# A scan-and-feed-forward layer: GpSimd adds two of four states in every fourth step, TensorE sums three parts there, and the schedule is set anew

## The diff under test

In every fourth whole step (`i % 4 == 3`) GpSimd adds states 0 and 1 of the step into a new tile `pair`, and TensorE sums three parts (`pair`, state 2, state 3) instead of four. TensorE now sums a whole step at once, after its four scans, where it summed each half step. At the front `W_in` is loaded in two halves, the x half ahead of the small vectors; the negated exponential of `A_log` is made one half step before the first `silu_u` instead of at the very start of ScalarE's program; four small tiles move to memory that is used again later. All tables, banks and turns are set anew: 8 turns come before half step 0 where 16 did, and the count is at 57 instead of 52. The diff is cut to its core; of the tables only a few entries are shown.

```diff
+PAIRED = (3,)
+PAIR_LAG = 1
 PE_AT = {
-    ("XT", 0): -32, ("Y01", 0): 30, ("Y23", 0): 36, ("FX", 0): 60, ("DT01", 0): -13, ("DT23", 0): 2, ("OUT", 0): 37,
-    ("PX0", 0): -28, ("PX1", 0): -28, ("BR", 0): -14, ("PZ0", 0): 4, ("PZ1", 0): -7, ("XT", 1): 4, ("Y01", 1): 54,
+    ("XT", 0): -35, ("Y01", 0): 30, ("Y23", 0): 34, ("FX", 0): 61, ("DT01", 0): -8, ("DT23", 0): -3, ("OUT", 0): 37,
+    ("PX0", 0): -32, ("PX1", 0): -34, ("BR", 0): -18, ("PZ0", 0): 2, ("PZ1", 0): -11, ("XT", 1): 6, ("Y01", 1): 55,
...
-TURN_AT = ((-20, -19, -19), (-19, -18, -18), (-18, -17, -17), (-17, -16, -16), (-16, -15, -15), (-15, -14, -14),
-           (-14, -13, -13), (-12, -11, -11), (-11, -10, -10), (-9, -8, -8), (-8, -7, -7), (-6, -5, -5), (-5, -4, -4),
-           (-3, -2, -2), (-2, -1, -1), (-1, 0, 0), (0, 1, 1), (1, 2, 2), (4, 5, 5), (5, 6, 6), (7, 8, 8), (8, 9, 9),
...
+TURN_AT = ((-30, -23, -23), (-29, -23, -23), (-27, -23, -23), (-8, -5, -5), (-7, -5, -5), (-3, -2, -2), (-2, -1, -1),
+           (-1, 0, 0), (0, 1, 1), (2, 3, 3), (3, 4, 4), (5, 6, 6), (6, 7, 7), (7, 8, 8), (8, 9, 9), (10, 11, 11),
...
-COUNT_AT = (52, 53, 54)
+COUNT_AT = (57, 58, 59)
...
+A_AT = ACT_AT["SILU_U", 0] - 1
...
+        pair = sb("pair", [P, T])
...
             sp.dma_start(x_tok[:, 0], x[0, 0:T, :].rearrange("(c p) d -> p c d", p=P)).then_inc(x_loaded[0], 16)
+            w_in_dram = m_in["W_in"].rearrange("(k p) n -> p k n", p=P)
+            sp.dma_start(w_in[:, :, 0:DI], w_in_dram[:, :, 0:DI]).then_inc(w_x_in, 16)
             for (name, n), lo in zip(ROWS, at):
                 src = (f_in if name in f_in else m_in)[name].rearrange("(k p) -> k p", p=P)
                 sp.dma_start(rows[lo:lo + n, :], src).then_inc(rows_in, 16)
-            sp.dma_start(w_in[:], m_in["W_in"].rearrange("(k p) n -> p k n", p=P)).then_inc(w_in_in, 16)
...
+            sp.dma_start(w_in[:, :, DI:], w_in_dram[:, :, DI:]).then_inc(w_z_in, 16)
...
+            def add_pair(p, t):
+
+                n = 2 * p + t // (2 * STEPS)
+                _, i, _, _, _ = half_step(t % PERIOD)
+                if i // NQ >= 1 or not is_first(n):
+
+                    wait(pool, h_summed, 2 * (STEPS * n + i - NQ + 1))
+                    pool.sem_inc(pool_passed, 1)
+                pool.wait_ge(scanned, STEPS * Q * n + Q * i + 2)
+                nc.gpsimd.tensor_tensor(pair[:], h[:, i % HS, 0, :], h[:, i % HS, 1, :], ALU.add
+                                        ).then_inc(paired, 1)
...
+                    if (t - PAIR_LAG) % 2 and half_step((t - PAIR_LAG) % PERIOD)[4] in PAIRED:
+                        if has_states(p, t - PAIR_LAG):
+                            add_pair(p, t - PAIR_LAG)
...
-            act.wait_ge(small_in, 48)
             act.preload_act_table_set(EXP_LN)
-            nc.scalar.activation(a_neg[:], a_neg[:], ACT.Exp).then_inc(a_exp, 1)
-            act.wait_ge(a_exp, 1)
-            nc.scalar.activation(a_neg[:], a_neg[:], ACT.Copy, scale=-1.0).then_inc(a_ready, 1)
-            act.wait_ge(a_ready, 1)
+
+            def make_a():
+                act.wait_ge(small_in, 48)
+                nc.scalar.activation(a_neg[:], a_neg[:], ACT.Exp).then_inc(a_exp, 1)
+                act.wait_ge(a_exp, 1)
+                nc.scalar.activation(a_neg[:], a_neg[:], ACT.Copy, scale=-1.0).then_inc(a_ready, 1)
+                act.wait_ge(a_ready, 1)
+                act.sem_inc(act_passed, 1)
...
                 def add_states(p, t):
 
                     n = 2 * p + t // (2 * STEPS)
-                    _, i, second, g, _ = half_step(t % PERIOD)
-                    if i % 8 == 0 and not second:
+                    _, i, _, g, _ = half_step(t % PERIOD)
+                    if i % 8 == 0:
                         wait(pe, y_taken, 2 * n + i // 8)
-                    pe.wait_ge(scanned, STEPS * Q * n + Q * i + 2 * second + 2)
-                    for k in range(2):
+                    pe.wait_ge(scanned, STEPS * Q * n + Q * i + Q)
+                    parts = [h[:, i % HS, k, :] for k in range(Q)]
+                    if i % NQ in PAIRED:
+                        pe.wait_ge(paired, pair_count(n, i))
+                        parts[0:2] = [pair[:]]
+                    for k, part in enumerate(parts):
                         for c in range(TB):
-                            first = i % 8 == 0 and second == 0 and k == 0 and c == 0
-                            mm = nc.tensor.matmul(ysum[:, g % 2, c, :],
-                                                  h[:, i % HS, 2 * second + k, c * P:(c + 1) * P], ident[:],
-                                                  start=first, stop=(i % NQ == NQ - 1 and second == 1 and k == 1),
+                            mm = nc.tensor.matmul(ysum[:, g % 2, c, :], part[:, c * P:(c + 1) * P], ident[:],
+                                                  start=(i % 8 == 0 and k == 0 and c == 0),
+                                                  stop=(i % NQ == NQ - 1 and k == len(parts) - 1),
                                                   is_transpose=True, skip_group_check=True)
-                    mm.then_inc(h_summed, 1)
+                    mm.then_inc(h_summed, 2)
...
-                        if has_states(p, t - SUM_LAG):
+                        if (t - SUM_LAG) % 2 and has_states(p, t - SUM_LAG):
                             add_states(p, t - SUM_LAG)
```

More of the change, by code:

```diff
@@ L35 @@
 SUM_LAG = 2
+PAIRED = (3,)
+PAIR_LAG = 1
 PE_AT = {
[9 rows of a table removed]
[9 rows of a table added]
 }
 ACT_AT = {
[L48 to L62, removed]
+    ("XT", 0): -35, ("XH", 0, 0): -30, ("YSUM", 0, 0): 21, ("Z", 0, 0): 4, ("SP_IN", 0, 0): -6,
@@ new lines @@
+    ("SP_OUT", 0, 0): -5, ("XH", 0, 1): -29, ("YSUM", 0, 1): 33, ("Z", 0, 1): -7, ("SP_IN", 0, 1): 0,
+    ("SP_OUT", 0, 1): 3, ("B", 0): -15, ("ROOT", 0): 45, ("NORM", 0): 60, ("FX", 0): 64, ("XT", 1): 9,
+    ("XH", 1, 0): 10, ("YSUM", 1, 0): 53, ("Z", 1, 0): 32, ("SP_IN", 1, 0): 21, ("SP_OUT", 1, 0): 22,
+    ("XH", 1, 1): 12, ("YSUM", 1, 1): 69, ("Z", 1, 1): 26, ("SP_IN", 1, 1): 37, ("SP_OUT", 1, 1): 37, ("B", 1): 22,
+    ("ROOT", 1): 75, ("NORM", 1): 76, ("FX", 1): 79, ("GATE_HIGH", 0): 87, ("HIDDEN", 1, 0): 105,
@@ new lines @@
+    ("HIGH", 1, 0): 111, ("HIDDEN", 2, 0): 122, ("HIGH", 2, 0): 137, ("GATE_HIGH", 1): 88, ("HIGH", 1, 1): 112,
+    ("HIGH", 2, 1): 139, ("GATE_HIGH", 2): 90, ("HIDDEN", 1, 2): 108, ("HIGH", 1, 2): 114, ("HIDDEN", 2, 2): 129,
+    ("HIGH", 2, 2): 139, ("GATE_HIGH", 3): 91, ("HIGH", 1, 3): 117, ("HIGH", 2, 3): 142, ("GATE_HIGH", 4): 95,
+    ("HIDDEN", 1, 4): 116, ("HIGH", 1, 4): 118, ("HIDDEN", 2, 4): 135, ("HIGH", 2, 4): 144, ("GATE_HIGH", 5): 95,
+    ("HIGH", 1, 5): 118, ("HIGH", 2, 5): 146, ("GATE_HIGH", 6): 99, ("HIDDEN", 1, 6): 117, ("HIGH", 1, 6): 118,
@@ L63 @@
+    ("HIDDEN", 2, 6): 141, ("HIGH", 2, 6): 147, ("GATE_HIGH", 7): 100, ("HIGH", 1, 7): 118, ("HIGH", 2, 7): 147,
+    "ROOT2": 160, "NORM2": 168, ("SILU_U", 0): -23, ("SILU_Z", 0): 19, ("SILU_U", 1): 19, ("SILU_Z", 1): 37,
+    ("SILU_GATE", 0): 83, ("SILU_GATE", 1): 90, ("CURVE", 1, 0): 110, ("CURVE", 1, 1): 117, ("CURVE", 2, 0): 136,
+    ("CURVE", 2, 1): 142,
 }
 DVE_AT = {
-    ("GATE_Y", 0, 0): 29, ("CONV", 0, 0): -28, ("SOFTPLUS", 0, 0): -5, ("GATE_Y", 0, 1): 34, ("CONV", 0, 1): -26,
-    ("SOFTPLUS", 0, 1): 3, ("RESIDUAL", 0): 37, ("FX", 0): 63, ("GATE_Y", 1, 0): 55, ("CONV", 1, 0): 11,
@@ L67 @@
[L67 to L71, removed]
@@ L72 @@
-    ("HIDDEN", 2, 1): 129, ("HIDDEN", 2, 3): 131, ("HIDDEN", 2, 5): 138, ("HIDDEN", 2, 7): 140,
+    ("GATE_Y", 0, 0): 31, ("CONV", 0, 0): -29, ("SOFTPLUS", 0, 0): -4, ("GATE_Y", 0, 1): 33, ("CONV", 0, 1): -25,
+    ("SOFTPLUS", 0, 1): 3, ("RESIDUAL", 0): 37, ("FX", 0): 70, ("GATE_Y", 1, 0): 55, ("CONV", 1, 0): 10,
+    ("SOFTPLUS", 1, 0): 22, ("GATE_Y", 1, 1): 69, ("CONV", 1, 1): 11, ("SOFTPLUS", 1, 1): 36, ("RESIDUAL", 1): 73,
+    ("FX", 1): 79, ("GATE", 0): 80, ("VALUE", 0): 84, ("GATE", 1): 80, ("VALUE", 1): 85, ("GATE", 2): 80,
@@ L73 @@
+    ("VALUE", 2): 87, ("GATE", 3): 81, ("VALUE", 3): 87, ("GATE", 4): 81, ("VALUE", 4): 90, ("GATE", 5): 88,
+    ("VALUE", 5): 90, ("GATE", 6): 88, ("VALUE", 6): 90, ("GATE", 7): 88, ("VALUE", 7): 92, "OUT": 147,
+    ("HIDDEN", 1, 1): 108, ("HIDDEN", 1, 3): 105, ("HIDDEN", 1, 5): 115, ("HIDDEN", 1, 7): 115,
+    ("HIDDEN", 2, 1): 122, ("HIDDEN", 2, 3): 129, ("HIDDEN", 2, 5): 134, ("HIDDEN", 2, 7): 139,
 }
 POOL_AT = {
-    ("PAD", 0): -39, ("KEEP", 0): -25, ("DU01", 0): -1, ("DU23", 0): 5, ("ADD_B", 0): 19, ("PAD", 1): -4,
@@ L76 @@
[L76 to L79, removed]
+    ("PAD", 0): -44, ("KEEP", 0): -15, ("DU01", 0): -1, ("DU23", 0): 6, ("ADD_B", 0): 15, ("PAD", 1): 11,
+    ("KEEP", 1): 17, ("DU01", 1): 30, ("DU23", 1): 45, ("ADD_B", 1): 70, ("LOW", 0, 0): 89, ("LOW", 0, 1): 95,
@@ L80 @@
+    ("LOW", 0, 2): 97, ("LOW", 0, 3): 99, ("LOW", 1, 0): 114, ("LOW", 1, 1): 115, ("LOW", 1, 2): 119,
+    ("LOW", 1, 3): 119, ("LOW", 2, 0): 140, ("LOW", 2, 1): 142, ("LOW", 2, 2): 146, ("LOW", 2, 3): 147,
```

(38 more changed lines are left out.)

## What the kernel has to compute

```
xh, z   = split(x @ W_in + b_in)            # 256 -> 2 x 512
xh      = silu(causal_conv4(xh))            # per channel
B       = xh @ W_x[:, 16:] + b_x[16:]       # 16 per token
delta   = softplus(xh @ W_dt + b_dt)        # 512 -> 512
h[n]    = exp(delta * A[n]) * h[n] + delta * B[n] * xh     # a scan over tokens, 16 states per channel
y       = (sum over n of h[n] + D * xh) * silu(z)
x       = layernorm(x + y @ W_out + b_out)
g       = silu(x @ w1.T * w1_s) * (x @ w2.T * w2_s)        # 256 -> 1024, weights -1, 0, 1 (scaled by 8)
g       = gelu(g @ h1.T * h1_s); g = gelu(g @ h2.T * h2_s) # 1024 -> 1024
x       = layernorm(x + g @ w3.T * w3_s)
```

## The kernel as it stood

| | before |
|---|---|
| time, median of 3 runs | 2676.55 us (2674.62 to 2682.02) |
| the profiled execution's own time | 2681.6 us |
| its span in the profile | 2679.7 us |
| mean granted TensorE clock | 0.977 |
| TensorE matmul busy | 2522.4 us (94%), 13747 instructions |
| TensorE weight load busy (overlaps) | 2121.5 us (79%) |
| VectorE busy | 2198.7 us (82%) |
| ScalarE busy | 2223.7 us (83%) |
| GpSimd busy | 1984.7 us (74%), 2185 instructions |
| the 16 DMA engines, mean | 115 GB/s |

### Its profile

The page is one execution under the profiler, slowest core; times in us unless marked ns, Lnnn a source line. Parts: engine busy times, 40 slices in busy tenths (PEclk is TensorE's granted clock), DMA queues, the critical chain, the costliest instruction groups (busy, mean ns, idle before and its releaser), DMA issues.

```text
span 2679.7 us, 50136 instructions
## 1 busy us (share of the span) xinstructions
PE 2522.4 (94%) x13747; PEld 2121.5 (79%) x13747; DVE 2198.7 (82%) x3804; ACT 2223.7 (83%) x4185; POOL 1984.7 (74%) x2185
## 2 busy tenths in 40 slices
PE   5768999999999999999999999999999999999986
PEld 4656888888878888888888888888888888887775
DVE  4999888897979879798897979889797988978621
ACT  5778889898988989898898989989898998988643
POOL 2667878778887877888787878878787887878622
PEclk8889999999999999999999999999999999999988
DMA  8431323333342323333233333323333333323232
GB/s 282 140 111 67 112 93 128 105 116 112 111 135 81 127 97 118 116 115 121 84 130 100 121 118 99 125 94 131 99 117 124 99 120 99 131 99 111 94 119 87
DMA packets 110858, 307.47 MB, mean 115 GB/s; under 512 B 12916, under 2 KB 34728, under 8 KB 110504
## 3 DMA queue, kind: packets, MB, share of 16 engines
q1 hardware_dynamic: 110504, 303.45, 34.2%
HBM read 274.57 MB, written 20.45 MB: 110 GB/s over the span
## 4 chain that ended last, share of the span: by engine, by line
PE 47%; DVE 19%; ACT 16%; issue 13%; POOL 2%; DVEq 1%; DMA 1%; ACTq 0%; SPq 0%; POOLq 0%
PE bank L1094 28%; DVE h L1361 10%; PE ysum L1128 7%; ACT decay L883 5%; PE bank L1081 3%; PE bank L1007 2%; PE bank L1033 2%; PE bank L1058 2%; ACT L728 2%; DVE raw_a L1312 2%; DVE bank L1245 2%; POOL drive L665 1%; PE bank L1107 1%; PE bank L1019 1%; ACT L823 1%
## 5 line engine op out<-in xcount | busy, mean ns | idle before, releaser
L1361 DVE TENSOR_TENSOR_SCAN h<-decay,state,drive 128x256 f32<-128x256 f32 x2048 | 1377.2, 731 | 181.7 <-ACT decay L883 130.8
L665 POOL TENSOR_TENSOR drive<-b_all,du 128x512 f32<-128x512 f32 x1024 | 1303.3, 1284 | 292.8 <-DVE h L1361 277.3
L883 ACT ACTIVATE decay<-delta,a_neg 128x256 f32<-128x256 f32 x2048 | 876.6, 468 | 118.1 <-DVE h L1361 83.2
L1128 PE MATMUL ysum<-ident,h 128*128 128x128 f32 x4096 | 565.5, 275 | 43.0 <-DVE h L1361 20.6
L1128 PEld LDWEIGHTS ysum<-ident,h 128*128 128x128 f32 x4096 | 485.1, 142 | 120.2 <-DVE h L1361 33.0
L1094 PE MATMUL bank<-b_hi,ring 128*128 128x512 f32 x1024 | 414.7, 405 | 15.4 <-POOL b_lo L625 8.7
L625 POOL TENSOR_TENSOR a_lo<-raw_a,a_hi 128x1024 fp32r<-128x1024 f32 x128 | 305.4, 2387 | 165.8 <-ACT a_hi L849 146.8
L1094 PE MATMUL bank<-a_hi,ring 128*128 128x512 f32 x1024 | 409.8, 400 | 4.7 <-DVE u L1245 3.6
L1094 PE MATMUL bank<-b_lo,ring 128*128 128x512 f32 x1024 | 402.5, 393 | 0.0
L1094 PE MATMUL bank<-a_lo,ring 128*128 128x512 f32 x1024 | 401.5, 392 | 0.0
L1081 PE MATMUL bank<-fx,ring 128*128 128x512 f32 x1024 | 286.5, 413 | 12.8 <-DVE u L1245 5.6
(11 more groups left out here) (105 smaller groups left out, 3469.5 us busy)
## 6 DMA issues: line engine op xcount, KB each, us to landing
ring<-w_scratch SPq DMA_DIRECT2D x320, 512.0 KB, 3.3
b_all<-b_scratch SPq DMA_DIRECT2D x128, 512.0 KB, 5.4
ring<-w_scratch SPq DMA_DIRECT2D x64, 256.0 KB, 2.7
w_scratch<-kept SPq DMA_DIRECT2D x40, 256.0 KB, 5.3
x_tok<-in_L_attn_x SPq DMA_DIRECT2D x32, 256.0 KB, 4.6
stage<-in_L_ffn_h_w SPq DMA_DIRECT2D x16, 512.0 KB, 5.8
xr_old<-xr_new SPq DMA_DIRECT2D x16, 512.0 KB, 4.2
out<-xr_old SPq DMA_DIRECT2D x32, 256.0 KB, 2.3
```

Of the source, the lines that this page charges most:

```text
L665: nc.gpsimd.tensor_tensor(drive[:, j % PAIRS], b_all[:, st:st + 2, :], du[:, g:g + 1, :].broadcast_to([P, 2, T]), ALU.mult).then_inc(drive ...
L883: nc.scalar.activation(decay[decay_slot(t)][:, k], delta[:, g, :], ACT.Exp, scale=a_neg[:, g, st:st + 1]).then_inc(decay_done, 1)
L1128: mm = nc.tensor.matmul(ysum[:, g % 2, c, :], h[:, i % HS, 2 * second + k, c * P:(c + 1) * P], ident[:], start=first, stop=(i % NQ == NQ - ...
L1361: nc.vector.tensor_tensor_scan(h[:, i % HS, 2 * second + k, :], decay[decay_slot(t)][:, k], drive[:, j % PAIRS, k, :], state[:, b, g, st:s ...
```

## A guess before measuring

The prediction took TensorE to bound the steady part. From 2676.5 us it took off 28 for removed matmuls, added 2 for waits and took off 6 for the front: about 2644 us, range 2622 to 2668.

## On the chip

The kernel now needs 2.2% more time.

| | before | after |
|---|---|---|
| median | 2679.3 us | 2739.4 us |
| runs | 2674.6 to 2686.2 | 2734.9 to 2744.5 |
| ratio of after to before, 95% interval | | 1.0225 [1.0209, 1.0242] |
| profiled execution, its span | 2681.6, 2679.7 us | 2739.3, 2737.4 us |

One correction to the text ahead of the prediction: a period has 64 half steps (32 for each batch), not 128, and ages wrap at 64. The 128 paired steps that the sum used hold (8 in each of 16 periods).

The account below looks back on a forecast made before the run.

Parts of the forecast that it names:

- The 128 paired steps: State sums: two matmuls fewer in each of 128 steps, 256 of 4096, and 128 GpSimd additions of 128x256.
- TensorE is the bound, so 28 us of removed work show: Steady part: TensorE, busy 586.84 of 600 us, loses 28 to 35 us of matmuls; about 28 us shows.
- worst case: Each of 128 steps: drive products 0.4 us late, scans and sums follow, placement adds waits; about 2690 us; slower: chance 0.07.
- The pair addition: its size: GpSimd: 128 additions at an estimated 0.64 to 0.7 us each, 82 to 90 us in all.
- The cost of its waits: GpSimd loses part of its lead every fourth step, VectorE may wait a little: 0 to 5 us, +2 in the sum.
- The front: Before step 0: eight turns instead of sixteen, x half loaded ahead; steps start 8 to 12 us sooner, 6 us net.
- The tail: End of the kernel: does the same work, with no term in the sum.

## Review

### Why the prediction was wrong

**Outcome.** 2644 us was forecast and 2739.4 us measured, 2.25% slower than before. The cause is in two parts of the change, each enough for most of the loss, and they overlap. The new tables alone, with no pair addition, took 2737 us against 2680.5 us with the old tables. The pair addition alone, with the old tables, took 2721.7 us against 2680.5 us. Whole-step sums and the front order cost nothing (2680.5 against 2680.5 us). What the loss is made of can be read from periods 2 to 13 of the two traces, 4.8 us longer each: TensorE's waits over 0.15 us made up 7.6 us a period instead of 3.4, and it stood at half clock for 4.5 us instead of 0.6, at most an estimated 2.0 us of lost work, while the 16 matmuls that are gone saved an estimated 1.7 us. That comes to 4.5 of the 4.8 us.

**The step that failed: "TensorE is the bound, so 28 us of removed work show".** It was read from 586.84 us busy in 600 us. That share only says that TensorE rarely waits; the chain of work that ended last ran through TensorE for just 47% of the span. The price was tested directly: with 256 matmuls left out and nothing put in their place, the kernel with the old tables gained 6 to 8 us of the 28, and TensorE's waits ahead of the state sums grew by 16.3 us. With the new tables it gained nothing (2738.2 against 2737.0 us). TensorE works through a fixed list, and at fixed places in it the removed work turned into waiting: 6.7 of the 16.3 us for VectorE's scans, and 9.6 us at the eleven places where the program's loop turns back, where the profile names no engine that TensorE waits for.

The Trainium skill ("Perfetto Trace Analysis", section "Identifying the Most-Contended Engine") says that the busy share of matmuls is no good measure of how close TensorE is to its limit, and that its headroom should be judged by the arithmetic it does against its peak and by the share of time that loads weights. By the second, the trace before reads 494.72 of 600 us, 82%, below ScalarE's 525.61 and VectorE's 518.61 us. The run with the matmuls left out is in line with that, 6 to 8 us gained of 28.

**The term left out: what the new tables do.** The prediction gave the re-placed steps no term of their own; it only named added waits in its worst case. In the changed kernel, VectorE frees a PSUM bank one half step before TensorE wants it, right where the period starts and VectorE is late. TensorE waits 2.7 to 4.6 us there in each of periods 4 to 14, and the granted clock falls to 0.50: in period 7 the eight matmuls behind the wait took 3.78 us, and 1.89 us in period 2, which has no such wait. Taking VectorE's one read of that bank one half step earlier made the kernel 33 us faster (2706.6 us): no fall of the clock remained in periods 2 to 14, and there was 1.0 us less waiting per period. The other 26 us to the kernel before were not taken apart.

The wait comes only where the loop turns back, at the start of periods 4 to 14. There ScalarE stood idle for 4.2 to 5.7 us with nothing in the profile to wait for, and VectorE behind it. At the start of periods 2 and 3, which run the same order of work unrolled or as the loop's first pass, ScalarE had no such idle time, VectorE scanned on and no bank was late. Period 2 took 155.4 us against 154.7 before, periods 4 to 13 took 162.7 against 157.2. So it seems to be the turn of the loop together with the new places that costs, and not the new places alone; no run changed the loop, and this is read from the traces only.

The Trainium skill (the same page, section "Optimization Strategy") says that the same gap repeating on the engine that should be saturated can mean that there is not enough SBUF or PSUM for the next tile. The trace agrees in part: when TensorE wanted a bank in period 7, at 1143.87 us, all four that these projections share were taken, the first until 1145.12 us. But the same four were enough once the one read came half a step earlier.

**The pair addition: its size was right, its place was not counted in full.** It was priced at 0.64 to 0.7 us and took 0.736 us. The cost of its waits was put at 0 to 5 us in all, 2 in the sum. The addition needs scans of its own step, while the drive products run up to four half steps ahead. With the old tables GpSimd stood 152.5 us before it between 250 and 2480 us, and VectorE's waits for drive products rose from 20.5 to 88.9 us with the addition alone, which cost 24 to 26 us. TensorE's use of the result cost 15 to 18 us more. The prediction's worst case, 2690 us, named this mechanism, late drive products that delay scans and sums, together with added waits by the new placement; the pair addition with the old tables alone took 2721.7 us. Moving the addition one whole step later in GpSimd's order, with the old tables, took 32 to 33 of the 41 us away (2688.5 us). Contention between the engines does not show: a scan took 0.731 us without the addition and 0.732 us with it, a drive product 1.284 us in both.

**The front was forecast 8 to 12 us sooner, 6 net.** It was reckoned from a first step at 56 us, but the decays at that time are those of the fourth half step; the first scan of the kernel before started at 52.0 us. The first scan now started 6.2 us sooner, but the first two periods took 11.3 us longer, so that stretch lost 5 us. The tail, forecast as the same, was 11.7 us shorter.

**Still open.** What holds a period of the old tables at 157 us when TensorE's work is taken away. The trace of before shows ScalarE idle for 3.22 us on "issue" at the start of period 7, and VectorE idle for 4.29 us behind it; 4.18 and 3.43 us in the changed kernel.

```profile
1116.58 0.88 ACT L883 ACTIVATE decay<-delta,a_neg 128x256 f32<-128x256 f32 x2 [3.22 <-issue]
```

```profile
1119.37 2.68 DVE L1361 TENSOR_TENSOR_SCAN h<-decay,state,drive 128x256 f32<-128x256 f32 x4 [4.29 <-POOL drive L665]
```

In all eleven traces of this case this idle time of ScalarE, 2.5 us or more, stands at the eleven turns of the loop and nowhere else between periods 2 and 14. Period 2, which no turn touches, was 2.5 us shorter than the mean of periods 4 to 13 before, and 7.3 us shorter in the changed kernel. Whether the turn sets the period was not tried; unrolling the loop or shortening it would tell.

The Trainium skill ("Runtime: NRT & Kernel Launch", section "Instruction fetch mechanics") says that a taken branch whose target lies outside the instructions at hand forces them to be fetched before execution goes on. The "issue" idle time at the turns of the loop, 3.22 us in the trace before, fits that, and no run here separates it from other causes.

### What to carry to other kernels

A busy share of 98% on an engine that works through a fixed order does not price the work in it: leave the work out once, with nothing in its place, and see what the time does, before paying another engine for it. When steps are re-placed, look for readers and claimants of the same bank one step apart at a point where an engine is late, the turn of a loop above all; here such a wait cost itself and the half clock that came with it. An operation that needs fresh results should stand in an engine's order where the next product would wait for the same results anyway, and no later than its user wants it.

### What the runs showed of the hardware

Short waits can cost more in clock than in waiting. At the start of each of periods 4 to 14 of the changed kernel TensorE had a wait of 0.5 to 1.1 us, a little work (0.87 us in period 7) and a wait of 2.7 to 4.6 us, and these came with 3.4 or 6.8 us at half clock. In the kernel before, a wait of 3.3 us at the start of period 6, with one of 1.3 us some 8 us ahead of it, came with none. With VectorE's one read moved the falls went and the period went from 161.9 to 159.3 us, with only 1.0 us less waiting.

A GpSimd addition of 128x256 float32 took 0.736 us and a product of twice the size 1.288 us, so halving the elements saved 43% and not half (two different operations, each the mean of its calls in the changed kernel).

Where the program's loop turned back, ScalarE stood idle for 2.5 us at least, with nothing in the profile that it waited for, in each of eleven turns of each of eleven traces. At the start of the unrolled period 2 and of the loop's first pass it did not.
